# Cross attention: the mask rows held in both halves of the array, each mask product on 64 rows

## What was changed

The mask is loaded twice, to partitions 0 to 31 and 64 to 95, and made into mask rows in both places. The mask product of the even bank uses partitions 0 to 63, and that of the odd bank partitions 64 to 127. The other rows stay zero. One more small transfer and one more small VectorE operation are done once, ahead of the pipeline.

```diff
-        mask8 = sb("mask8", [NB, S], mybir.dt.uint8)
+        mask8 = sb("mask8", [128, S], mybir.dt.uint8)
...
-            sp.dma_start(mask8[:], K.A["mask_BxS2_bf1"]).then_inc(mask_in, 16)
+            for n in range(2):
+                sp.dma_start(mask8[64 * n:64 * n + NB], K.A["mask_BxS2_bf1"]).then_inc(mask_in, 16)
...
-            dve.wait_ge(mask_in, 16)
+            dve.wait_ge(mask_in, 16 * 2)
             dve.wait_ge(mzero, 1)
-            nc.vector.tensor_scalar(mrow[0:NB], mask8[:], -1.0, 1e30, ALU.add, ALU.mult).then_inc(prep, 1)
+            for n in range(2):
+                part = slice(64 * n, 64 * n + NB)
+                nc.vector.tensor_scalar(mrow[part], mask8[part], -1.0, 1e30, ALU.add, ALU.mult).then_inc(prep, 1)
...
                         for odd in range(2):
+                            rows = slice(64 * odd, 64 * odd + 64)
                             nc.tensor.matmul(score[odd][:].rearrange("q (h n k) -> q h n k", h=2, n=2)[:, :, 0],
-                                             K.identb[:, i4:i4 + 1].to_broadcast([128, S]),
-                                             mrow[:].unsqueeze(1).to_broadcast([128, 2, S]),
+                                             K.identb[rows, 64 * odd + i4:64 * odd + i4 + 1].to_broadcast([64, S]),
+                                             mrow[rows].unsqueeze(1).to_broadcast([64, 2, S]),
                                              start=True, stop=False, skip_group_check=True)
```

More of the change, by code:

```diff
@@ L1432, in _ @@
             act.wait_ge(w_s, 3)
-            act.wait_ge(prep, 2)
+            act.wait_ge(prep, 3)
             def squares(i, b, c):
@@ L1492, in _ @@
             pe.wait_ge(K.wx1_in, K.n_in[K.wx1_in.name])
-            pe.wait_ge(prep, 2)
+            pe.wait_ge(prep, 3)
             pe.wait_ge(w_s, 3)
```

## The computation

```python
qn = rmsnorm(q, qn_g) * scale
kn = rmsnorm(k, kn_g)
sim = jnp.einsum('bhid,bhjd->bhij', qn, kn)
max_neg = -jnp.finfo(sim.dtype).max
padded_mask = jnp.concatenate([mask, jnp.ones((b, m), bool)], axis=1)
sim = jnp.where(padded_mask[:, None, None, :], sim, max_neg)
attn = jax.nn.softmax(sim.astype(jnp.float32), axis=-1).astype(sim.dtype)
out = jnp.einsum('bhij,bhjd->bhid', attn, v)
out = out.transpose(0, 2, 1, 3).reshape(b, m, h * d)
return out @ Wout + bout
```

## Baseline

| | |
|---|---|
| time, median of 3 runs | 1757.49 us (1756.15 to 1758.22) |
| the profiled execution, its own time | 1755.3 us |
| its span | 1753.5 us |
| TensorE matmul busy | 1531.2 us (87%), 12020 instructions |
| TensorE weight load busy | 1161.2 us (66%) |
| VectorE busy | 1346.2 us (77%) |
| ScalarE busy | 1199.1 us (68%) |
| GpSimd busy | 1081.3 us (62%) |
| mean granted TensorE clock | 0.938 |

### One profiled run, no edit

The page is one execution under the profiler, slowest core; times in us unless marked ns, Lnnn a source line. Parts: engine busy times, 40 slices in busy tenths (PEclk is TensorE's granted clock), DMA queues, the critical chain, the costliest instruction groups (busy, mean ns, idle before and its releaser), DMA issues. The chain is left out here.

```text
span 1753.5 us, 36393 instructions
## 1 busy us (share of the span) xinstructions
PE 1531.2 (87%) x12020; PEld 1161.2 (66%) x12020; DVE 1346.2 (77%) x3289; ACT 1199.1 (68%) x3064; POOL 1081.3 (62%) x1410
## 2 busy tenths in 40 slices
PE   5999997599999778648999999999999999998565
PEld 3666665477777567636777777777777777776232
DVE  4777773768787658758888888888888988875685
ACT  4778784355555467448878778877877877875585
POOL 2444544156777647577767767767777776750387
PEclk9999999799999979969999999999999999999655
DMA  8200000053243100000000000000000000000000
GB/s 195 65 2 2 2 2 2 1 106 97 91 103 94 43 1 1 1 1 1 1 2 1 1 2 1 1 2 2 1 1 2 1 2 1 2 2 1 6 22 23
DMA packets 39496, 38.94 MB, mean 22 GB/s; under 512 B 7016, under 2 KB 27472, under 8 KB 39184
## 3 DMA queue, kind: packets, MB, share of 16 engines
q1 hardware_dynamic: 39312, 36.63, 8.0%
HBM read 34.38 MB, written 2.23 MB: 21 GB/s over the span
## 5 line engine op out<-in xcount | busy, mean ns | idle before, releaser
L1457 ACT ACTIVATE e_prob<-psum,e_neg_max 128x256 f32<-128x256 f32 x512 | 235.9, 473 | 161.6 <-DVE e_neg_max L1345 161.6
L1285 POOL TENSOR_TENSOR e_rs<-e_ssm,minus_half 128x8 f32<-128x8 f32 x192 | 330.6, 1722 | 16.0
L1499 PE MATMUL psum<-e_w_part,e_nT_part 128*128 128x512 f32 x960 | 292.4, 425 | 9.4 <-ACT e_v L1487 2.6
L812 POOL TENSOR_TENSOR c_hid_part<-wg,c_hid_part 128x512 fp32r<-128x512 f32 x112 | 166.2, 1502 | 91.8 <-ACT c_hid_part L871 91.8
L1345 DVE TENSOR_REDUCE e_neg_max<-psum 128x2 f32<-128x512 f32 x256 | 163.7, 681 | 74.5 <-PE psum L1543 72.2
L1283 POOL TENSOR_SCALAR e_ssm<-e_ss 128x8 f32<-128x8 f32 x192 | 73.8, 384 | 193.7 <-DVE e_ss L1365 193.7
L1499 PEld LDWEIGHTS psum<-e_w_part,e_nT_part 128*128 128x128 f32 x960 | 164.7, 193 | 40.4 <-ACT e_v L1487 12.4
L1560 PE MATMUL psum<-ident,e_prob 128*128 128x128 f32 x1024 | 161.8, 281 | 7.7 <-DVE e_probT L1351 7.7
L367 ACT ACTIVATE a_prob<-psum,a_neg_max 128x128 f32<-128x128 f32 x512 | 139.9, 393 | 19.1 <-DVE a_neg_max L303 19.1
L1359 DVE TENSOR_SCALAR e_prob<-e_prob,e_rden 128x256 f32<-128x256 f32 x512 | 146.1, 349 | 4.5
L1543 PE MATMUL psum<-e_kT,e_qT 64*128 64x256 f32 x1024 | 146.1, 404 | 0.0
(11 more groups left out here) (265 smaller groups left out, 3747.3 us busy)
## 6 DMA issues: line engine op xcount, KB each, us to landing
c_wide<-comb_rows SPq DMA_DIRECT2D x32, 256.0 KB, 3.4
c_wide<-comb_rows SPq DMA_DIRECT2D x16, 224.0 KB, 3.0
c_wide<-comb_rows SPq DMA_DIRECT2D x16, 192.0 KB, 3.1
c_wide<-comb_rows SPq DMA_DIRECT2D x16, 160.0 KB, 3.0
ctx_tok<-in_ctx SPq DMA_DIRECT2D x4, 512.0 KB, 6.9
c_wide<-comb_rows SPq DMA_DIRECT2D x16, 128.0 KB, 3.2
out_dram<-f_xo SPq DMA_DIRECT2D x32, 64.0 KB, 1.6
x_tok<-in_x SPq DMA_DIRECT2D x4, 448.0 KB, 6.9
```

The source lines that it names most:

```text
L812: nc.gpsimd.tensor_tensor(hidp[1][:, n % PARTS], hid[:, n % RING], hidp[0][:, n % PARTS].bitcast(F32), ALU.subtract).then_inc(hl_s, 1)
L1285: nc.gpsimd.tensor_tensor(rs[:, c], ssm[:, c], K.half[:, 0:8], ALU.pow).then_inc(rs_s, 1)
L1457: last = nc.scalar.activation(prob[:, b4, h], score[odd][:, 256 * n:256 * n + 256], ACT.Exp, bias=neg_max[:, b4, h:h + 1], accum_out=den[: ...
L1499: last = nc.tensor.matmul(dst, nTp[m][:, i % 4, src], w_p[n][:, c0:c0 + 512], start=(k == 0), stop=(k == 2))
```

## Timing with the edit

Faster: a run takes 0.67% less time than it did.

| | before | after |
|---|---|---|
| time, median | 1756.82 us (1755.27 to 1758.22, 4 runs) | 1745.05 us (1744.08 to 1745.54, 4 runs) |
| ratio | | 0.9933, 95% interval 0.992 to 0.9945 |
| the profiled execution, its own time | 1755.3 us | 1744.92 us |
| its span | 1753.5 us | 1743.1 us |
| TensorE matmul busy | 1531.2 us | 1512.0 us |

The kernel is 11.8 us faster, 0.7%. L1540 is now the mask product, L1547 the scores, L1520 the values, L1564 the transposes of the probabilities, L1587 the transposes of queries and keys, L1502 the projections and L1608 the output projection.

What follows compares the result with a forecast made beforehand. TensorE was taken to bound the cross attention stage. Overlap saves 14 us; about 3.5 us taken back by the VectorE wait and at most about a microsecond of one-time work leave about -10 us: 1747 us, range 1737 to 1756.

Steps and rivals of the forecast that it cites:

- overlap of the two mask products: Cross attention, each mask pair: the second half-height product should run beside the first, removing one of two, 0.11 us.
- The saving of one pair: Cross attention, each mask pair: 0.11 us less; four pairs a batch over 32 batches, 128 x 0.11 = 14 us.
- the step from full to half array: TensorE around each mask pair: about 0.1 us, expected to move ahead of the pair, not to vanish.
- The part given back: Just after each batch's first pair: the wait for VectorE can take back that pair's share, a quarter, about 3.5 us.
- The step that failed: Cross attention stage: apart from the wait for VectorE's query copy, TensorE's operations follow each other without a gap.
- the wait for the queries: Cross attention, once a batch: TensorE waits for VectorE's scaled copy of transposed queries, 13.3 us, 28 times over 720 us.
- The one-time cost: Second mask transfer and second small VectorE operation, done once: at most about a microsecond, by estimate.
- The way to slower: Mask pairs: no overlap, array step paid before and after each; 128 x 0.1 us added, 1770 us; slower had chance 0.07.

## Afterwards

### Why the prediction was right

The forecast was 1747 us, by overlap of the two mask products; 1745.05 us was measured against 1756.82 before, 11.8 us less where 10 had been summed. The cross attention stage alone became 12.6 us shorter (848.1 to 835.5 us). The main cause is as forecast: the two 64-row mask products start together (both at 1209.66 us in the trace), where two 128-row products took their turns, 0.11 us each. That it is overlap, and not cheaper products, was shown by doing one of them twice: the added 64-row product cost 0.10 us a time, about as much as a full one (0.11), and made the stage 6.8 us longer. The total came out close partly by luck, since two terms were off in opposite directions. Each batch has four mask pairs, in slots 0, 2, 4 and 6 of the pipeline's turn.

- **The saving of one pair, put at 0.11 us, is 0.2 us.** From the mask pair's start to the values it went from 1.38 to 1.08 us, and 0.10 us moved ahead of the pair. The prediction had the step from full to half array right: 0.1 us, moved and not removed. It missed that the first float32 score instructions take 0.32 us in place of 0.22 when they come first behind this step. With the bfloat16 mask pair first on the halves, the scores take 0.96 us and not 1.06. Without any mask product they took 1.07 us again, and the stage was only 1.2 us shorter than with the masks: the pair of the changed kernel costs almost nothing, because the scores behind it are 0.1 us shorter. Gross, the change saves 4 x 0.2 = 0.8 us a batch, not 0.44.
- **The part given back, put at a quarter of the saving (that of the first pair, to a wait for VectorE's copy of the queries), is half of it, and it is that of two other pairs.** A batch went from 26.06 to 25.65 us, 0.41 us. With only the products of slots 0 and 4 on 64 rows the kernel took 1745.49 us, the whole gain; with only those of slots 2 and 6 it took 1755.59 us, and its stage was 0.4 us shorter than before. Behind slot 2, VectorE works through its own queue to the row maxima, then ScalarE does four exponentials and copies the values out of the bank that the next product needs. From the transposes that waited for the queries to that product it is 5.46 to 5.48 us in the traces of all six kernels, whatever the masks cost. From the products ahead of slot 6 to the transposes of slot 7, where VectorE's copy of the probabilities comes last in its queue, it is 5.55 or 5.56 us in all six. The wait for VectorE's queries stayed at 13.2 us (13.3 before) and took nothing back: from the start of the values behind slot 0's scores to the transposes that end this wait it is 4.41 or 4.42 us in all six traces, so the wait moves with the scores.
- **The step that failed is that TensorE, but for the wait for the queries, works without a gap.** Before the change, four transposes ahead of the product behind slot 2 took 0.72 us from start to start (1210.18 to 1210.90), where four transposes take 0.36 to 0.46 us elsewhere: a hole of about 0.3 us in nearly every batch, though the list of waits had it twice with 0.7 us in all. A matmul's record runs some 0.17 us past the next start, and so it covers more than half of such a hole; the 0.12 us left over is too short for the list. Start-to-start distances would have shown that slot 2's saving had nowhere to go. Slot 6 looked free: the distance before was 0.46 us against 0.43 for the same group elsewhere, a hole of 0.03 us. There VectorE sets the pace, and only its own rows show it: it works without a pause to its copy of the probabilities, and from its four multiplications to that copy it is 3.45 us both before and after.
- **The one-time cost, put at most at about 1 us, is not seen.** With the second transfer and the second VectorE operation in, and 64-row products in slots 2 and 6 only, the kernel took 1755.59 us against 1757.23 before: not longer.
- **The way to slower did not come.** It needed products that don't overlap and the step paid twice; they do overlap, and the step is paid once.

### What to carry to other kernels

Here two products of 64 rows on opposite halves of the array, in two banks and next to each other, ran at the price of one (0.12 us for the pair, 0.11 for one on all rows). It also paid to have this short bfloat16 pair first behind the step from full-height work: the float32 ones behind it then took 0.96 us and not 1.06. Before counting such a saving for every place where it falls, follow each place to the next wait of TensorE: a distance between two of its instructions that other engines set swallows all savings inside it. Look for such places by start-to-start distances and not only by the list of waits: the records of matmuls overlap, and here the list missed a hole of 0.3 us a batch. Where two engines are level, as ahead of slot 7, only the rows of the other engine tell.

### What the runs showed of the hardware beside this

**The halves keep their own pace.** With one mask product more on one half, the first score started 0.13 us after the first mask product and 0.01 us after the third, and the delay of 0.1 us showed at the end of the scores. So the second mask product of that half did not hold back the other half. The rows don't say which half an instruction is on; this is inferred from the starts.

**TensorE's pace about doubles at one of two times near the start, and everything behind it is moved by about 3 us.** In the first stage, which no kernel here changes, the same four instructions take 2.08 us and later 1.13 us, or 2.01 and 1.06 us from their start to that of the next ones. That is close to the ratio of the two levels of the clock, 1.2 and 2.4 GHz. But the granted clock reads 1.00 on both sides, so that it is the clock is inferred, not shown. Here are the last slow group and the first fast one in the kernel before, and then in the changed kernel:

```profile
27.16 2.08 PE L396 MATMUL psum<-a_kmask,a_q 32*128 32x512 f32 x4
...
32.03 1.13 PE L396 MATMUL psum<-a_kmask,a_q 32*128 32x512 f32 x4
```

```profile
36.17 2.08 PE L396 MATMUL psum<-a_kmask,a_q 32*128 32x512 f32 x4
...
40.96 1.13 PE L396 MATMUL psum<-a_kmask,a_q 32*128 32x512 f32 x4
```

TensorE had been busy without a gap ahead of the rise in both (8.00 of 8.00 us from 22 to 30 us; in the changed kernel 18.00 of 18.00 us from 22 to 40 us). ScalarE's last exponential of that stage starts at 270.3 us in the one and at 273.5 us in the other. Of the six profiled executions three are of each kind: before, even bank twice and slots 2 and 6 at 270.3 to 270.7 us; after, slots 0 and 4 and no mask at 273.0 to 273.8 us. Kernels that do the same on TensorE up to there fall on either side, and the second mask transfer does not decide it: of the five kernels that have it, two rose early and three late. So total times of single executions can differ by about 3 us for a reason that is not in the edit, and differences of a few microseconds are better read from the length of the changed stage. What decides between the two times is not shown.
